# Local attention layers: every transpose as pairs of 64-row transposes, one PSUM bank per job, new orders of work

**Profile.** The page is one execution under the profiler, slowest core; times in us unless marked ns, Lnnn a source line. Parts: engine busy times, 40 slices in busy tenths (PEclk is TensorE's granted clock), DMA queues, the critical chain, the costliest instruction groups (busy, mean ns, idle before and its releaser), DMA issues.

```text
span 4010.2 us, 97419 instructions
## 1 busy us (share of the span) xinstructions
PE 3892.7 (97%) x33164; PEld 2792.5 (70%) x33164; DVE 3002.2 (75%) x5305; ACT 2694.0 (67%) x7154; POOL 2153.5 (54%) x1351
## 2 busy tenths in 40 slices
PE   8999999999689999999999999999999999999998
PEld 4666546666356777777777777777777777777777
DVE  6888558886778777777777777777777777777775
ACT  4776537766646677677767667776767767766775
POOL 2000010000138777777777777777777777776764
PEclk8999989999799999999999999999999999999999
DMA  6111042220130001110012000120011100121110
GB/s 166 44 47 42 21 126 77 58 53 21 63 125 22 19 23 43 40 43 19 23 53 55 22 17 22 54 54 19 23 45 40 46 17 22 52 55 26 24 27 20
DMA packets 103131, 177.34 MB, mean 44 GB/s; under 512 B 27140, under 2 KB 61728, under 8 KB 102560
## 3 DMA queue, kind: packets, MB, share of 16 engines
q1 hardware_dynamic: 101920, 169.54, 15.6%
q0 software_dynamic: 768, 2.10, 0.4%
HBM read 94.77 MB, written 23.07 MB: 29 GB/s over the span
## 4 chain that ended last, share of the span: by engine, by line
PE 69%; issue 1%; POOL 0%; ACT 0%; DVE 0%; POOLq 0%; ACTq 0%; DVEq 0%
PE PS L2385 24%; PE PS L2503 11%; PE PS L2479 8%; PE PS L2518 7%; PE PS L2468 5%; PE PS L2426 5%; PE PS L2405 2%; PE PS L2435 2%; PE PS L2395 2%; PE PS L2449 2%; PE PS L2507 1%; PE PS L2488 1%; PE PS L2371 1%; POOL rinv L2304 0%; ACT probs L2657 0%
## 5 line engine op out<-in xcount | busy, mean ns | idle before, releaser
L2385 PE MATMUL PS<-B,xT 128*128 128x512 f32 x2304 | 1055.5, 595 | 1.5 <-POOL hidden L2275 1.5
L2330 POOL TENSOR_TENSOR probs<-probs,prob_recip 128x512 f32<-128x512 f32 x384 | 569.9, 1486 | 377.8 <-DVE prob_recip L2786 377.8
L1014 DVE TENSOR_REDUCE maxima<-PS 128x1 f32<-128x512 f32 x1024 | 632.6, 681 | 110.8 <-PE PS L848 110.3
L2385 PEld LDWEIGHTS PS<-B,xT 128*128 128x128 f32 x2304 | 424.7, 191 | 383.4 <-issue 373.3
L978 ACT ACTIVATE probs<-PS 128x512 f32<-128x512 f32 x1024 | 519.9, 603 | 155.6 <-PE PS L862 155.1
L2294 POOL TENSOR_TENSOR swp<-raw,table 128x512 f32<-128x512 f32 x384 | 614.4, 1611 | 3.7 <-DVE ss L2728 3.6
L2657 ACT ACTIVATE probs<-probs,neg 128x128 f32<-128x128 f32 x1536 | 596.7, 401 | 7.3 <-DVE neg L2780 6.2
L2304 POOL TENSOR_TENSOR rinv<-ssm,power 128x32 f32<-128x32 f32 x96 | 524.2, 5460 | 3.5 <-DVE ssm L2735 2.3
L2503 PE MATMUL PS<-xnT,B 128*128 128x128 f32 x3840 | 475.6, 275 | 0.9 <-issue 0.9
L2503 PEld LDWEIGHTS PS<-xnT,B 128*128 128x128 f32 x3840 | 451.6, 192 | 2.2 <-issue 2.1
L848 PE MATMUL PS<-k_stack,q_stack 112*128 112x512 f32 (+1 forms) x1024 | 430.1, 441 | 8.3 <-PEq L715 5.5
(11 more groups left out here) (285 smaller groups left out, 7320.6 us busy)
## 6 DMA issues: line engine op xcount, KB each, us to landing
V_window<-V SPq DMA_DIRECT2D x180, 256.0 KB, 2.9
B<-in_L_ffn_Wqkv SPq DMA_DIRECT2D x18, 1024.0 KB, 5.6
B<-in_L_ffn_W SPq DMA_DIRECT2D x18, 640.0 KB, 4.7
q_stack<-spin_qk SPq DMA_DIRECT2D x128, 80.0 KB
k_stack<-spin_qk SPq DMA_DIRECT2D x128, 80.0 KB
tok_qk<-H SPq DMA_DIRECT2D x32, 256.0 KB
q_stack<-tok_qk SPq DMA_DIRECT2D x128, 64.0 KB, 2.7
k_stack<-tok_qk SPq DMA_DIRECT2D x128, 64.0 KB, 2.7
```

The costliest lines, as they stand in the source:

```text
L1014: dve.tensor_reduce(maxima[:, k // 2, k % 2:k % 2 + 1], SM(r, k), AX.X, ALU.max).then_inc(sm_maxed, 1)
L2330: pool.tensor_tensor(view, view, psr[:, 4 * q:4 * q + 4].rearrange("p (h o) -> p h o", o=1) .to_broadcast([P, 4, P]), ALU.mult).then_inc(p ...
L2385: mm = pe.matmul(wide(kind, half, j), xT[:, k, at:at + P], rhs, start=(k == 0), stop=(k == DC - 1))
```

**Starting point.**

- Time, median of 3 runs: 4010.72 us (4009.77 to 4011.57)
- Profiled execution, its own time: 4012.01 us
- Its span in the trace: 4010.2 us
- Granted TensorE clock, mean share of full speed: 0.984
- TensorE matmuls (PE) busy: 3892.7 us (97%)
- TensorE weight loads (PEld) busy: 2792.5 us (70%)
- VectorE (DVE) busy: 3002.2 us (75%)
- ScalarE (ACT) busy: 2694.0 us (67%)
- GpSimd (POOL) busy: 2153.5 us (54%)

**Reference program.**

```python
def local_attention(q, k, v):          # b, 16 heads, n = 512, d = 64; window w = 64
    bq, bk, bv = (t.reshape(b, h, nw, w, d) for t in (q, k, v))
    # each window of queries looks at its own window of keys and the one before
    bk2, bv2 = look(bk), look(bv)
    sim = jnp.einsum('bhwie,bhwje->bhwij', bq, bk2) * QK_SCALE
    sim = jnp.where(mask, -jnp.finfo(sim.dtype).max, sim)
    return jnp.einsum('bhwij,bhwje->bhwie', softmax(sim, -1), bv2)

def attn_layer(x, Wqkv, qs, ksc, Wo):
    q, k, v = heads(jnp.split(x @ Wqkv, 3, -1))
    q, k = l2norm(q) * qs, l2norm(k) * ksc
    q, k = rotary(q), rotary(k)        # cos, sin and a scale by position
    return local_attention(q, k, v) @ Wo

def ffn_layer(x, g, bln, W1, b1, W2, b2):
    a, gate = jnp.split((layernorm(x) * g + bln) @ W1 + b1, 2, -1)
    return a * gelu(gate) @ W2 + b2
```

**Modification.** Queries, keys and both halves of the probabilities are turned by sixteen 64-row transposes for each eight 128-row ones. Each pair writes two banks, one per window, and one semaphore signals both. The copies out of PSUM go by window in place of by heads. Each job has a fixed bank, the last number in `JOBS`, and `area_free` looks for the job that last used that bank. Scores of either half wait for both copies of the queries and of the keys. The order of jobs in a step is new on every engine; that of TensorE is shown below. On ScalarE the exponentials come in the order 1, 0, 2, 3, both gelu parts stand between exponentials 2 and 3, and the copy of x stands between the two copies of probabilities. On VectorE the masks come in the order 1, 0, 3, 2, and both gates stand ahead of the copy of the queries' second window. GpSimd normalises probabilities in the order 1, 0, 2, 3. On the DMA queue some loads stand in another order. `transpose_k` is written as `transpose_q`, and ScalarE's `take_p` copies the second window of each half, VectorE's the first.

```diff
-        W_JOBS = [("k", 0, 1), ("f", 2, 5), ("k", 1, 1), ("f", 0, 5), ("f", 1, 5), ("s", 0, 2), ("s", 2, 2), ("s", 1, 2), ("s", 3, 2), ("v", 1, 1), ("q", 0, 0), ("q", 1, 0), ("v", 0, 1)]
-        T_JOBS = [("x", 0, 0), ("qt", 0, 2), ("p", 0, 3), ("qt", 1, 2), ("kt", 1, 2), ("kt", 0, 2), ("p", 1, 3), ("p", 2, 3), ("p", 3, 3), ("o", 0, 3), ("o", 1, 3), ("xn", 0, 4)]
-        W_BANKS, T_BANKS = 4, 3
-        NARROW_JOBS = [("w2", 0, 5), ("wo", 0, 3)]
+        JOBS = [("k", 1, 1, 1), ("f", 0, 5, 5), ("qt", 0, 2, 2), ("qt", 1, 2, 4), ("f", 2, 5, 3), ("f", 1, 5, 2), ("k", 0, 1, 6), ("kt", 0, 2, 3), ("kt", 1, 2, 5), ("p", 0, 3, 0), ("p", 1, 3, 1), ("x", 0, 0, 4), ("p", 2, 3, 6), ("p", 3, 3, 5), ("s", 2, 2, 3), ("s", 3, 2, 0), ("s", 0, 2, 1), ("s", 1, 2, 4), ("o", 0, 3, 2), ("o", 1, 3, 5), ("v", 1, 1, 6), ("q", 0, 0, 5), ("xn", 0, 4, 4), ("q", 1, 0, 4), ("v", 0, 1, 6)]
+        NARROW_JOBS = [("w2", 0, 5, 0), ("wo", 0, 3, 0)]
...
+            bank, t, back = jobs[at][3], n + jobs[at][2], 0
...
+                k, x, lag, other = jobs[at]
+                if other != bank:
+                    continue
...
+        def bank_of(kind, index):
+
+            return c.PS[:, [b for k, x, _, b in JOBS if (k, x) == (kind, index)][0], :]
...
-                def transpose_q(tile, half):
-                    n, j, ly = tile
-                    area_free(pe, T_JOBS, "qt", half, n, T_BANKS)
-                    bank = turned("qt", half, j)
+                def transpose_q(tile):
+
+                    n, j, ly = tile
+                    for v in range(2):
+                        area_free(pe, JOBS, "qt", v, n)
                     pe.wait_ge(rotated[0], n + 1)
-                    for i in range(4):
-                        pair = 4 * half + i
-                        mm = pe.transpose(bank[:, i * P:(i + 1) * P], rot[:, 0, 2 * pair:2 * pair + 2, :].rearrange("p h d -> p (h d)"), c.ident[:, :])
-                    mm.then_inc(qt_done[half], 1)
-
-                def transpose_k(tile, half):
-                    n, j, ly = tile
-                    area_free(pe, T_JOBS, "kt", half, n, T_BANKS)
-                    bank = turned("kt", half, j)
+                    pe.sem_inc(S["pe_settled"], 1)
+                    for pair in range(PAIRS):
+                        for v in range(2):
+                            rows = slice(v * WINDOW, (v + 1) * WINDOW)
+                            mm = pe.transpose(bank_of("qt", v)[:, pair * WINDOW:(pair + 1) * WINDOW],
+                                              rot[rows, 0, 2 * pair:2 * pair + 2, :].rearrange("p h d -> p (h d)"), c.ident[rows, rows])
+                    mm.then_inc(qt_done, 1)
...
-                    pe.wait_ge(kt_taken[u], n + 1)
-                    pe.wait_ge(qt_taken[u], n + 1)
+                        area_free(pe, JOBS, "s", 2 * u + w, n)
+                    for v in range(2):
+                        pe.wait_ge(kt_taken[v], n + 1)
+                        pe.wait_ge(qt_taken[v], n + 1)
                     pe.sem_inc(S["pe_settled"], 1)
...
-                def transpose_p(tile, q):
-                    n, j, ly = tile
-                    area_free(pe, T_JOBS, "p", q, n, T_BANKS)
-                    bank = turned("p", q, j)
-                    pe.wait_ge(probs_ready[q], n + 1)
-                    for i in range(4):
-                        mm = pe.transpose(bank[:, i * P:(i + 1) * P], probs[:, 4 * q + i, :], c.ident[:, :])
-                    mm.then_inc(p_done[q], 1)
-
-                def transpose_p_halves(tile):
+                def transpose_p(tile, u):
 
                     n, j, ly = tile
                     for v in range(2):
-                        area_free(pe, T_JOBS, "p", 2 + v, n, T_BANKS)
-                    for q in (2, 3):
-                        pe.wait_ge(probs_ready[q], n + 1)
+                        area_free(pe, JOBS, "p", 2 * u + v, n)
+                    for w in range(2):
+                        pe.wait_ge(probs_ready[2 * u + w], n + 1)
                     pe.sem_inc(S["pe_settled"], 1)
                     for i in range(8):
                         for v in range(2):
                             rows = slice(v * WINDOW, (v + 1) * WINDOW)
-                            mm = pe.transpose(turned("p", 2 + v, j)[:, i * WINDOW:(i + 1) * WINDOW], probs[rows, 8 + i, :], c.ident[rows, rows])
-                    mm.then_inc(p_done[2], 1)
+                            mm = pe.transpose(bank_of("p", 2 * u + v)[:, i * WINDOW:(i + 1) * WINDOW], probs[rows, 8 * u + i, :], c.ident[rows, rows])
+                    mm.then_inc(p_done[u], 1)
...
                     if t1:
-                        project(t1, "k", 0)
-                    if t0:
-                        transpose_x(t0)
+                        project(t1, "k", 1)
+                    if t5:
+                        ffn_in(t5, 0)
+                    if t2:
+                        transpose_q(t2)
                     if t5:
                         ffn_in(t5, 2)
+                    if t5:
+                        ffn_in(t5, 1)
+                    if t1:
+                        project(t1, "k", 0)
                     if t2:
-                        transpose_q(t2, 0)
-                    if t1:
-                        project(t1, "k", 1)
+                        transpose_k(t2)
                     if t3:
                         transpose_p(t3, 0)
                     if t5:
-                        ffn_in(t5, 0)
-                    if t2:
-                        transpose_q(t2, 1)
-                    if t2:
-                        transpose_k(t2, 1)
-                    if t2:
-                        transpose_k(t2, 0)
-                    if t5:
-                        ffn_in(t5, 1)
+                        ffn_out(t5)
+                    if t0:
+                        transpose_x(t0)
                     if t3:
                         transpose_p(t3, 1)
-                    if t3:
-                        transpose_p_halves(t3)
+                    if t2:
+                        scores(t2, 1)
                     if t2:
                         scores(t2, 0)
-                    if t2:
-                        scores(t2, 1)
                     if t3:
                         weigh(t3, 0)
                     if t3:
                         weigh(t3, 1)
-                    if t5:
-                        ffn_out(t5)
                     if t1:
                         project(t1, "v", 1)
                     if t0:
                         project(t0, "q", 0)
                     if t4:
                         transpose_xn(t4)
+                    if t3:
+                        project_out(t3)
                     if t0:
                         project(t0, "q", 1)
-                    if t3:
-                        project_out(t3)
                     if t1:
                         project(t1, "v", 0)
...
+                def take_k(tile, v):
+                    n, j, ly = tile
+                    act.wait_ge(kt_done, n + 1)
+                    for u in range(2):
+                        wait(act, s_done[u], n - 2)
+                    src = bank_of("kt", v).rearrange("p (i t) -> p i t", i=PAIRS)
+                    at = WINDOW + (j % 4) * P + v * WINDOW
+                    ins_ = act.activation(kT[:, :, at:at + WINDOW], src, ACT.Copy)
+                    if j % 4 == 3 and v == 1:
+                        ins_ = act.activation(kT[:, :, 0:WINDOW], src, ACT.Copy)
+                    ins_.then_inc(kt_taken[v], 1)
...
+                def take_q(tile, v):
+                    n, j, ly = tile
+                    dve.wait_ge(qt_done, n + 1)
+                    for u in range(2):
+                        wait(dve, s_done[u], n - 1)
+                    dve.tensor_copy(qT[:, j % 2, :].rearrange("p (i t) -> p i t", i=PAIRS)[:, :, v * WINDOW:(v + 1) * WINDOW],
+                                    bank_of("qt", v).rearrange("p (i t) -> p i t", i=PAIRS)).then_inc(qt_taken[v], 1)
```

More of the change, by code:

```diff
@@ L2021, in local_layers @@
         q_taken, k_taken, v_taken = some("q_taken"), some("k_taken"), some("v_taken")
-        qt_done, kt_done, qt_taken, kt_taken = some("qt_done"), some("kt_done"), some("qt_taken"), some("kt_taken")
+        qt_done, kt_done, qt_taken, kt_taken = c.sem("qt_done"), c.sem("kt_done"), some("qt_taken"), some("kt_taken")
         ss_ready, cos_done, swp_done, summed, rotated = some("ss_ready"), some("cos_done"), some("swp_done"), some("summed"), some("rotated")
@@ L2025, in local_layers @@
         neg_done, exp_done, sums_ready, probs_ready = some("neg_done", 4), some("exp_done", 4), some("sums_ready", 4), some("probs_ready", 4)
-        p_done, p_taken = some("p_done", 3), some("p_taken", 4)
+        p_done, p_taken = some("p_done"), some("p_taken", 4)
         masked = some("masked", 4)
@@ L2047, in local_layers, with area_free @@
         LAST_LAG = 6
-        def area_free(pe, jobs, kind, index, n, banks=1):
```

(202 more changed lines are left out.)

62 lines of the change are left out of this document (18 added, 44 removed).

**Effect.** The kernel now needs 1.1% less time.

The changed kernel takes 3969.32 us, median of 4 runs (3966.30 to 3971.75), against 4011.14 us before. The ratio is 0.9893, with a 95% interval from 0.9881 to 0.9905: 41.8 us faster, inside the range of the prediction and near its 3974 us.

A forecast was written before the change was run, and what follows sets the result against it. The prediction took TensorE to bound the local layers: 66 us saved by three groups of 64-row transposes, less 29 us for entries and exits, gave 37 us faster, so 3974 us, range 3945 to 4006 us.

The forecast's parts named there:

- TensorE's stream sets the end of the local layers: Local layers, 1400 to 3800 us: TensorE is busy 398 to 399 of every 400 us, so its stream moves the end.
- the other engines have time in hand: Local layers: VectorE, ScalarE and GpSimd work about 301, 281 and 295 of 400 us, a quarter of the time free.
- the work of the other engines stays: VectorE, ScalarE and GpSimd copy the same number of elements in as many instructions, so their work does not change.
- the saving: Queries, keys and first half of probabilities in 64-row transposes: 3 x 0.23 = 0.69 us a tile, 66 us over 96 tiles.
- The way in: Entering 64-row transposes costs TensorE about 0.10 us; two added entries a tile, at queries and keys, some 19 us.
- The way out: Leaving 64-row transposes costs TensorE perhaps 0.05 us; two added exits a tile, some 10 us.
- the price of 0.64 us: Sixteen existing 64-row transposes for eight heads take 0.64 us on TensorE, against 0.87 us for eight 128-row ones.
- the waits of TensorE: TensorE's waits between 1400 and 3800 us come to 6.5 us in all.
- The rival ending: One copy late in every tile, TensorE waiting about 0.8 us each, 77 us; kernel ends near 4050 us; slower 0.10.
- the tightest reuse of a bank: Queries' first bank, rewritten by the feed-forward after one block of some 1.3 us; a 0.69 us copy must fit.

**Why the time came out where it was predicted, and which steps missed.**

**What bounds.** The prediction said that TensorE's stream sets the end of the local layers and that the other engines have time in hand. That held: TensorE is busy for 399.6 of 400 us after the change too. It also said that the work of the other engines stays. That was not quite so: in the same 400 us VectorE worked 291 us in place of 301 and GpSimd 253 in place of 295. GpSimd worked only 238 us with the old form of transposes on the new banks and orders, so its fall does not come from the form; as neither engine sets the end, this was not followed up. The main cause of the gain is TensorE's shorter step (its jobs from one weighing of the values to the next, one tile's worth): sixteen 64-row transposes, called a half group below, replace eight 128-row ones, a full group, in three places, and a usual step falls from 29.073 to 28.640 us. With only these three groups put back to 128 rows, and the new banks and orders kept, the step is 29.073 us again and the kernel takes 4000.67 us. So the form accounts for 31.3 of the 41.8 us, and the new banks and orders for 10.1.

That the time came out so near to 3974 us is in part luck. The prediction put all of its 37 us on the form and nothing on the banks and orders: the form brought 5.7 us less, and the banks and orders brought 10.1 that it did not have.

**The terms of the sum.** Medians of the distance from the first matmul of a block to that of the next, in us, between 1400 and 3800 us; "full" is the changed kernel with the three groups put back:

| Block in TensorE's order | full | changed | queries full | keys and probabilities apart |
|---|---|---|---|---|
| feed-forward, ahead of the queries | 1.784 | 1.878 | 1.784 | 1.878 |
| queries | 0.873 | 0.644 | 0.873 | 0.647 |
| feed-forward, behind the queries | 3.117 | 3.218 | 3.117 | 3.312 (probabilities follow) |
| projection ahead of the keys | 1.719 | 1.813 | 1.813 | 1.915 |
| keys | 0.873 | 0.551 | 0.551 | 0.645 |
| probabilities, first half | 0.873 | 0.600 | 0.600 | 0.641 |
| feed-forward out | 2.593 | 2.694 | 2.694 | 2.694 |
| step | 29.073 | 28.640 | 28.673 | 28.973 |

The prediction set the saving at 0.69 us a step (0.23 for each group), two more ways into the half form (the block ahead takes longer) at 0.10 us, and two ways out (the block behind takes longer) at about 0.05 us, together 0.39 us. Measured are 0.229 + 0.322 + 0.273 = 0.824 us saved, 0.094 + 0.094 us for the ways in, and 0.101 + 0.101 us for the ways out, together 0.434 us. The way in was right. Two terms missed and set each other off. The way out costs twice the 0.05 us, which was a guess with no row behind it. And the price of 0.64 us, read from the one half group that existed, holds some 0.09 us of its own change of form: where a group is followed by another in the same form it takes 0.551 us.

**What the groups are worth.** A half group that stands alone between full matmuls pays back nearly all that it saves: with the queries alone put back to full transposes the step grows by only 0.033 us and the kernel takes 3968.5 us, no more than 3969.3. Keys and probabilities stand side by side and share one way in and one way out, and that pair earns 0.322 + 0.273 - 0.094 - 0.101 = 0.400 of the 0.434 us. With the two moved apart, by one projection of 1.72 us and nothing else, the step grows by 0.333 us and the kernel takes 4003.1 us. With all three groups apart the half form is worth nothing: 4003.1 us, against 4000.7 us with all three groups in full form. So the gain needs both, the form and the order of work that puts two half groups together.

The Trainium skill says of this, on the page "TensorEngine Tiling (Array Packing)", section "Key Properties": "Changing tiling mode (not just tile) drains the TensorE". The traces agree: about 0.09 us going in and 0.10 us coming out to full matmuls are lost where the form changes, and no such loss is seen between two half groups, the first of which takes 0.551 us, less than any other.

**What the prediction did not have.** It took the waits of TensorE (6.5 us between 1400 and 3800 us) for no term of the sum. Before, one step in four, 22 in all, lost 0.34 us, as a bank came free late behind the extra copy of the keys, and one of these lost 1.2 us more inside the weighing of the values, which the copy does not explain; all stops together are 8.8 us. With the transposes of before and the new banks and orders, all of them are gone and the kernel takes 4000.67 us in place of 4010.80. They are not the whole of these 10.1 us: by the traces the stretch behind the last weighing is also 5.3 us shorter (30.7 for 36.0 us), and the first weighing starts 3.2 us later (1232.3 for 1229.1 us). Moving the copy alone ahead of the gelus, in the kernel before, took the stop ahead of the transposes away but put one of 0.26 us into the scores, and the time of 4009.0 us was not clearly below the 4012.0 us of the kernel before timed with it. So this one move was not enough. Whether the banks or the orders remove the stop was not tried.

**What was given back.** Between the kernel with the three groups put back and the changed one, the step alone would give 0.433 x 95 = 41.1 us; 31.3 us were measured. The changed kernel has thirteen new stops of TensorE, 5.4 us together, in the weighing of the values, and the other kernel has none there. The first two and the last three steps, in which the pipeline fills and drains, are together 24.8 us shorter than five usual ones, where with the groups put back they are 26.1 us shorter. The first weighing starts 2.2 us later (1234.5 for 1232.3 us); 1.1 us of that is there already when the local layers begin (1179.15 for 1178.08 us), ahead of all in which these two kernels differ. The stops lie partly inside a run of matmuls that waits for no other engine, for instance 0.32 us at 1861.18:

```profile
1860.63 0.29 PE L2461 MATMUL PS<-probs,V 128*64 128x64 f32 x4
1860.74 0.29 PE L2461 MATMUL PS<-probs,V_window 128*64 128x64 f32 x4
1861.18 0.34 PE L2461 MATMUL PS<-probs,V 128*64 128x64 f32 x4 [0.15 <-issue]
```

Several come back every sixteen steps, at the same place of each layer. The trace has a lead. Each of the ten stops over 0.15 us ends 1.3 to 1.5 us after a 16 KB transfer of the queue for instructions (q8 in the profile) has landed, of which there are 206 between 1400 and 3800 us, one in about 12 us. The same holds for the stop of 1.2 us in the kernel before (1.3 us after such a landing). So TensorE may be waiting for its instructions, of which the changed kernel has more. That is not shown: most such transfers bring no stop, and no run changed them.

**The rival ending.** The prediction feared that one copy would come late in every tile and cost 0.8 us each time. It did not. The timeline of VectorE in the changed kernel shows the copy of the queries' first window, the tightest reuse of a bank that it had named:

```profile
3025.19 0.69 DVE L2749 COPY qT<-PS 128x512 f32<-128x512 f32 x1 [3.17 <-PE PS L2391]
```

VectorE had waited 3.17 us for the transposes; the copy ends at 3025.88 us, and the matmuls that write its bank again start at 3026.51, so 0.6 us were left.

**What to carry to other kernels.**

Where matmuls overlap, price a block by the distance to the next block's start, and look at the neighbours' distances too: a change of array form is paid by them. Put groups of the same narrow form next to each other, since one that stands alone may earn nothing, here 0.03 us of 0.23. A wait for a bank that one move of a copy removes may come back at the next bank, so read the later jobs of the same step before counting it as gained.

**What the runs showed of the hardware.**

Sixteen transposes of 64 rows by 128 columns take 0.551 us when the same form follows, 0.034 us for each, against 0.109 us for each 128-row transpose (0.873 for eight). Twice the instructions so take 0.63 of the time. A change of form at the array costs TensorE 0.09 us in the block ahead and 0.10 us in the block behind; the half group itself takes 0.64 to 0.65 us where it stands alone, and 0.600 as the second of a pair. The profile shows no idle time there: from 1400 to 1800 us TensorE counts as busy for 400.00 of 400 us in the kernel with the queries put back just as in the one with all three groups put back, though their steps differ by 0.4 us.
